# Attention output kept with channels on partitions: head sums turned to 128x8 for the reciprocal, projection per head batch without transposes

## The chip, the cores and the metric

The kernel runs on one core of a Trainium2 chip. Five engines work side by side and wait for each other by semaphores: TensorE (PE; its weight loads are listed as PEld), VectorE (DVE), ScalarE (ACT), GpSimd (POOL) and SyncE (SP), which here only issues transfers. Each engine takes its own instructions in the order in which they are written. The metric is the device time of one execution in microseconds (us). Lower is better.

## The reference

256 tokens of 192 channels go through three parts, each added to its input:

```python
x = x + L0_conv(group_norm(x))       # 12-head attention with relative position terms
t = t + L1_attn(layer_norm(t))       # 12-head causal attention
t = t + L1_ffn(layer_norm(t))        # 8 experts, the best 2 for each token
```

Both attentions end alike; head dimension 16, 12 heads:

```python
attn = softmax(scores, axis=-1)
out  = einsum('bqk,bkd->bqd', attn, v)     # per head
out  = out.reshape(tokens, 192)
return out @ proj_w + proj_b
```

## The kernel before

Everything stays in SBUF between the stages. The program is written out engine by engine, with a named semaphore for each hand-over, so the order on each engine is the order of the code. The two attention layers run through the same functions with l = 0 and l = 1; semaphores of a layer carry the prefix L0_ or L1_.

The 12 heads are worked in NB = 3 batches of BATCH = 4. For each batch TensorE computes the scores (`scores`), from which VectorE takes the negated row maxima (`maxima`, `turned`), and then for each head the transposed scores less the maximum (`scores_T(h)`, banks 4 and 5 in turn). ScalarE exponentiates each head into `PT` (line 407). `values(b)` multiplies the batch by `V`. `V` has VW = 32 columns for each head: 16 channels, a column of ones, and zeros; so four heads fill the 128 partitions of a bank, and partition 16 of each group of 32 holds the sum of the head's exponentials. VectorE copies the batch to `OS[:, b, :]` (`drained`, line 622): channels on partitions, 256 tokens along the free dimension, unnormalized.

Behind the last batch comes a chain:

1. TensorE turns `OS` with six transposes so that tokens are on partitions (line 941, semaphore `O_ps`).
2. VectorE takes the reciprocals of the 2 x 12 sums (line 634) and multiplies (line 636) into `OA`, which is `xn`.
3. TensorE turns `OA` back with four transposes (`transpose_tokens`, line 767, semaphore `OT_ps`).
4. ScalarE copies the result to `OT` (line 413).
5. TensorE projects: two halves of 96 channels, two blocks of 128 tokens (`over_channels`, lines 773 and 774, semaphore `proj_ps`). The bias rides on a row of ones in `OT`.
6. VectorE adds to the residual `xs` (line 641), and the next normalization begins.

Between these steps TensorE runs products into banks that nobody reads (`keep_warm`, line 780).

Beside the attention the expert weights are prepared. SP loads pieces of gate and up weights into two staging buffers (line 235); a piece waits until GpSimd has finished with the one two before. ScalarE casts each third of a piece to float16 (`upper`, line 339), and GpSimd subtracts this from the float32 value to get the lower half (`lower`, line 293). The places of the casts among ScalarE's own work are written out: some follow the last exponential of each batch. SP's queue at the start is: x, constants, `wqkv` of layer 0, biases, `rel`, gate/up piece 0, `wproj` of layer 0, `wqkv` of layer 1, piece 1, `wproj` of layer 1, router, first `down` group.

Of the kernel before, what the change touches and what calls it, by code (L numbers as in the profile page):

```python
# [56 lines left out]
NSPLIT = 3  # L57
NDOWN, DLEAD = 4, 2
GATE_BANKS, UP_BANKS = (0, 1), (2, 3, 7)
EARLY = 2 * 2 * 3 * DIM + 2 * 2 * DIM + GH * 2 * REL + 2 * TOKENS + TC * HEADS * VW + BATCH * 2 * TOKENS + NB * TOKENS + 12  # L60
LASTCUT = -(-NCH[-1] // 2) * CW[-1]

PIECES = [(e, 0, NCH[e] * CW[e]) for e in range(EXPERTS - 1)] + [
# [12 lines left out]


C_ID, C_M, C_MT, C_IOTA, C_OH, C_BIT, C_LT = 0, 128, 256, 384, 512, 576, 592
C_N = 656


def constants():


    p = np.arange(P)
    c = np.zeros((P, C_N), np.float32)
    c[:, C_ID:C_ID + P] = np.eye(P)
    c[:, C_M:C_M + P] = NEG * (p[None, :] > p[:, None])
    c[:, C_MT:C_MT + P] = NEG * (p[:, None] > p[None, :])
    c[:, C_IOTA:C_IOTA + P] = p[None, :]  # L90
    for t in range(TC):
        tok = t * P + p
        c[p, C_OH + t * 2 * SIDE + tok // SIDE] = 1.0
        c[p, C_OH + t * 2 * SIDE + SIDE + tok % SIDE] = 1.0
        for s in range(4):
            bit = 8 >> s
            c[:, C_BIT + s * 4 + t] = ((SIDE - 1 - tok // SIDE) & bit) > 0
            c[:, C_BIT + s * 4 + 2 + t] = ((SIDE - 1 - tok % SIDE) & bit) > 0
    lt = np.tril(np.ones((EXPERTS, EXPERTS)), -1)
    c[:, C_LT:C_LT + EXPERTS * EXPERTS] = lt.reshape(1, -1)  # L100
    return c


def hybrid_kernel(nc, x, cst_d, wqkv0_d, rel_d, wproj0_d, wqkv1_d, wproj1_d, biases_d, router_d, gateup_d, down_d, out):
    with ExitStack() as ctx:
        def sb(name, shape, dt=F32):
            return ctx.enter_context(nc.sbuf_tensor(name, shape, dt))
# [18 lines left out]
        def place(rows, *shape):  # L126

            n = int(np.prod(shape))
            got = early[0:rows, taken[0]:taken[0] + n]
            taken[0] += n  # L130
            assert taken[0] <= EARLY
            names = "abcd"[:len(shape)]
            return got.rearrange(f"p ({' '.join(names)}) -> p {' '.join(names)}", **dict(zip(names[1:], shape[1:])))

        wlin = place(HALF + 1, 2, 2 * 4 * DIM)
        wqkv = [wlin[:, :, l * 4 * DIM:l * 4 * DIM + 3 * DIM] for l in range(2)]
        wproj = [wlin[:, :, l * 4 * DIM + 3 * DIM:(l + 1) * 4 * DIM] for l in range(2)]
# [34 lines left out]
        QT, KT = (shared[0:STACK, at[i]:at[i + 1]].bitcast(F16).rearrange("p (h n) -> p h n", h=HEADS) for i in (3, 4))  # L172
        negm = sb("negm", [P, TC, P], BF16)
        negmT = sb("negmT", [P, 2, TOKENS], BF16)
        rcp = sb("rcp", [P, TC, HEADS])
        OA = xn
        OT = sb("OT", [HALF + 1, 2, TOKENS])
        gst = sb("gst", [P, 4, GROUPS])
        lst = sb("lst", [P, TC, 6])
        lmv = sb("lmv", [P, TC, 2])  # L180
# [50 lines left out]
        @block.sync  # L231
        def _(sp):
            def load_gateup(p):
                e, c0, c1 = PIECES[p]
                sp.dma_start(staged_piece(p), gateup_d[:, :, COL0[e] + c0:COL0[e] + c1]).then_inc(sem(f"gateup{p}_in"), 16)

            def load_down(g):
                c0, c1 = CH0[DOWN_GROUPS[g]], CH0[DOWN_GROUPS[g + 1]]
                sp.dma_start(wd_sb[:, c0:c1, :], down_d[:, c0:c1, :]).then_inc(sem(f"down{g}_in"), 16)

            sp.dma_start(xs[:], x.rearrange("(t p) c -> p t c", p=P)).then_inc(sem("x_in"), 16)
            sp.dma_start(cst[:], cst_d).then_inc(sem("cst_in"), 16)
            sp.dma_start(wqkv[0][0:HALF], wqkv0_d).then_inc(sem("wqkv0_in"), 16)
            sp.dma_start(wlin[HALF:HALF + 1, 1, :], biases_d).then_inc(sem("biases_in"), 16)
            sp.dma_start(wrel, rel_d).then_inc(sem("wrel_in"), 16)
            load_gateup(0)
            sp.dma_start(wproj[0][0:HALF], wproj0_d).then_inc(sem("wproj0_in"), 16)
            sp.dma_start(wqkv[1][0:HALF], wqkv1_d).then_inc(sem("wqkv1_in"), 16)
            load_gateup(1)
            sp.dma_start(wproj[1][0:HALF], wproj1_d).then_inc(sem("wproj1_in"), 16)  # L250
# [12 lines left out]
            sp.wait_ge(sem("out_done"), 16 * TC)  # L263
# [68 lines left out]
        def _(act):  # L332
# [20 lines left out]
            for l in range(2):  # L353
# [47 lines left out]
                for h in range(HEADS):  # L401
# [6 lines left out]
                    if h % BATCH == BATCH - 1:  # L408
                        for p, m in ((((2, 0), (2, 1)), ((2, 2), (3, 0)), ((3, 1), (3, 2))),
                                     (((5, 2),), ((6, 0),), ((6, 1),)))[l][b]:  # L410
                            upper(p, m)
                act.wait_ge(sem(L + "OT_ps"), 1)
                a.copy(OT[0:HALF, :, :], PS[0:HALF, 2, :].rearrange("p (c n) -> p c n", c=2)).then_inc(sem(L + "OT"), 1)
                if l == 1:
                    act.wait_ge(sem("L1_PV"), NB)
                places = (((4, 0), (4, 1), (4, 2)), ((6, 2), (7, 0), (7, 1), (7, 2)))[l]
# [71 lines left out]
        def _(dve):  # L488
# [56 lines left out]
            def attention(l):  # L545
# [79 lines left out]
                turned(0)
                for b in range(NB):
                    if b + 1 < NB:
                        maxima(b + 1)
                        turned(b + 1)
                    drained(b)  # L630

                dve.wait_ge(sem(L + "O_ps"), 1)
                on = PS[:, 0:2, 0:HEADS * VW].rearrange("p t (h e) -> p t h e", e=VW)
                link(v.reciprocal(rcp[:], on[:, :, :, HD]))
                for t in range(TC):
                    v.tensor_tensor(OA[:, t, :].rearrange("p (h d) -> p h d", h=HEADS), on[:, t, :, 0:HD],
                                    rcp[:, t, :].unsqueeze(2).broadcast_to([P, HEADS, HD]), ALU.mult).then_inc(sem(L + "OA"), 1)
# [105 lines left out]
            v.memset(OT[HALF:HALF + 1, :, :], 1.0).then_inc(sem("OT_row_set"), 1)  # L743
            dve.wait_ge(sem("x_in"), 16)
            group_norm()
            attention(0)
# [12 lines left out]
        def _(pe):  # L759
# [38 lines left out]
            for l in range(2):  # L798
# [111 lines left out]
                def values(b):  # L910
# [10 lines left out]
                                     skip_group_check=True)  # L921
                    ins.then_inc(sem(L + "PV"), 1)

                scores(0)
                pe.wait_ge(sem(L + "KT"), NB)
                keep_warm(4, (10, 8)[l])
                maxima_rows(0)
                for b in range(NB):
                    if b + 1 < NB:
                        scores(b + 1)  # L930
                    for i in range(BATCH):
                        scores_T(b * BATCH + i)
# [219 lines left out]
```

## Time and profile before

| | us |
|---|---|
| median of 3 runs | 166.19 |
| lowest and highest | 165.73, 166.94 |
| profiled execution, its own time | 165.03 |
| span of the profiled execution | 163.2 |
| PE busy in it | 144.0 (88%) |
| PEld, DVE, ACT, POOL busy | 106.7, 86.4, 89.7, 81.4 |

The span runs from the first to the last instruction; what lies around it belongs to the execution's own time. An engine's busy time is the sum of its instructions, not what the span waits for. Matmuls are pipelined, and the busy time of PE holds the filler products too.

### The profile page before, as it was taken

Reading aid. Unit: us, or ns where it says so; the run is one execution under the profiler, and the core shown is the slowest. Engines: PE = TensorE matmul, PEld = TensorE weight load, DVE = VectorE, ACT = ScalarE, POOL = GpSimd, SP = SyncE. Lnnn points to the kernel's source line nnn. Section 1 sums busy time; section 2 is a strip of 40 time slices with the busy share of each in tenths; the row PEclk is TensorE's granted clock in tenths of the full one; section 3 lists DMA queues with packets and bytes.
Section 4 is the critical chain, followed back from the end, with each engine's and each line's share of the span. In section 5 each row is a group of like instructions: output and inputs, shape, how many; then the busy total and the mean of one; then the engine's idle time right before and its main releaser. Section 6 shows DMA issues by size and latency. Waiting matters only on the chain.

```text
span 163.2 us, 4086 instructions
## 1 busy us (share of the span) xinstructions
PE 144.0 (88%) x1640; PEld 106.7 (65%) x1640; DVE 86.4 (53%) x232; ACT 89.7 (55%) x200; POOL 81.4 (50%) x83
## 2 busy tenths in 40 slices
PE   7899988896799799988897899989998999999940
PEld 3446656553456378766463447889998999999820
DVE  2540787755133246643226597876656555636451
ACT  3024397449836269558566636548655666566510
POOL 3930003956774008963753035889995555345400
PEclk9999999999999999999999999999999999999985
DMA  5999400089868900756202920000000000000001
GB/s 147 295 271 389 200 4 0 0 255 412 318 263 286 391 4 0 272 229 234 87 4 67 434 90 0 4 4 0 4 0 8 0 4 0 4 4 0 4 2 54
DMA packets 5959, 19.36 MB, mean 119 GB/s; under 512 B 465, under 2 KB 1841, under 8 KB 5426
## 3 DMA queue, kind: packets, MB, share of 16 engines
q1 hardware_dynamic: 5938, 19.08, 33.1%
q8 instruction: 14, 0.23, 0.6%
q14 instruction: 7, 0.06, 0.1%
HBM read 18.88 MB, written 0.20 MB: 117 GB/s over the span
## 4 chain that ended last, share of the span: by engine, by line
PE 65%; DVE 15%; ACT 8%; issue 3%; DMA 3%; POOL 3%; DVEq 0%; POOLq 0%; ACTq 0%
PE PS L1022 12%; PE PS L1068 8%; PE PS L780 8%; PE PS L1029 6%; PE PS L773 4%; PE PS L774 4%; ACT early L407 4%; DMA staged<-in_gateup 3%; PE PS L845 3%; PE PS L919 3%; PE PS L904 2%; PE PS L990 2%; PE PS L1078 2%; PE PS L767 2%; POOL wgu_sb L293 2%
## 5 line engine op out<-in xcount | busy, mean ns | idle before, releaser
L293 POOL TENSOR_TENSOR wgu_sb<-staged,wgu_sb 128x432 f16<-128x432 f32 (+6 forms) x21 | 35.2, 1699 | 23.5 <-ACT wgu_sb L339 14.4
L780 PE MATMUL PS<-neg 128*128 128x512 f16 x131 | 32.7, 390 | 1.2 <-POOL neg L269 1.0
L301 POOL TENSOR_TENSOR wdh<-wd_sb,wdh 120x384 f16<-120x384 f32 (+11 forms) x26 | 21.7, 846 | 15.8 <-ACT wdh L441 12.8
L692 DVE TENSOR_TENSOR sel<-PS,sel 122x256 f16<-122x256 f32 (+13 forms) x33 | 13.1, 398 | 19.5 <-ACT sel L452 19.5
L780 PEld LDWEIGHTS PS<-neg 128*128 128x128 f16 x131 | 12.6, 100 | 14.0 <-issue 1.7
L1022 PE MATMUL PS<-early,wgu_sb 128*120 128x128 f16 (+6 forms) x282 | 20.5, 222 | 0.0
L1068 PE MATMUL PS<-wdh,sel 122*128 122x192 f16 (+7 forms) x180 | 18.8, 245 | 0.8 <-DVE sel L692 0.7
L441 ACT CAST wdh<-wd_sb 120x384 f16<-120x384 f32 (+11 forms) x26 | 12.4, 480 | 11.6 <-PE PS L1068 11.6
L1022 PEld LDWEIGHTS PS<-early,wgu_sb 128*120 128x120 f16 (+6 forms) x282 | 17.9, 128 | 1.2
L339 ACT CAST wgu_sb<-staged 128x432 f16<-128x432 f32 (+6 forms) x21 | 17.4, 867 | 2.2 <-DMA staged<-in_gateup 2.2
L407 ACT ACTIVATE early<-PS 128x512 f32<-128x512 f32 (+1 forms) x24 | 12.2, 542 | 7.7 <-PE PS L907 7.7
L1068 PEld LDWEIGHTS PS<-wdh,sel 122*128 122x128 f16 (+7 forms) x180 | 14.3, 97 | 1.3 <-issue 1.1
L610 DVE TENSOR_REDUCE negm<-PS 128x4 bf16<-128x1024 f32 (+1 forms) x12 | 12.5, 1086 | 3.5 <-PE PS L877 2.2
L452 ACT CAST sel<-PS 122x256 f16<-122x256 f32 (+13 forms) x33 | 11.6, 351 | 4.8 <-DVE PS L725 3.7
L725 DVE TENSOR_TENSOR PS<-early,PS 122x256 f32<-122x256 f32 (+13 forms) x33 | 13.1, 398 | 0.8 <-ACT early L468 0.7
L904 PE MATMUL PS<-shared 112*128 112x256 f16 (+1 forms) x48 | 11.5, 262 | 1.9 <-ACT early L407 1.5
L468 ACT ACTIVATE early<-PS 122x256 f32<-122x256 f32 (+13 forms) x33 | 12.2, 371 | 0.8 <-PE PS L1031 0.8
L1029 PE MATMUL PS<-early,wgu_sb 64*120 64x128 f16 (+6 forms) x141 | 11.3, 221 | 1.5 <-DVE sel L692 1.5
L1031 PE MATMUL PS<-early,wgu_sb 64*120 64x128 f16 (+6 forms) x141 | 11.4, 222 | 0.0
L907 PE MATMUL PS<-negmT,sel 128*128 128x256 bf16 (+1 forms) x48 | 11.1, 259 | 0.0
L1029 PEld LDWEIGHTS PS<-early,wgu_sb 64*120 64x120 f16 (+6 forms) x141 | 9.0, 125 | 2.9 <-issue 1.7
L306 POOL MEMSET shared<- 128x768 f16 x2 | 1.4, 738 | 17.5 <-PE PS L845 17.5
(166 smaller groups left out, 264.6 us busy)
## 6 DMA issues: line engine op xcount, KB each, us to landing
staged<-in_gateup SPq DMA_DIRECT2D x1, 1980.0 KB, 7.5
wd_sb<-in_down SPq DMA_DIRECT2D x1, 1920.0 KB, 12.6
staged<-in_gateup SPq DMA_DIRECT2D x1, 1633.5 KB, 6.8
wd_sb<-in_down SPq DMA_DIRECT2D x1, 1536.0 KB, 10.3
staged<-in_gateup SPq DMA_DIRECT2D x1, 1344.0 KB, 6.8
staged<-in_gateup SPq DMA_DIRECT2D x1, 1281.0 KB, 5.8
shared<-in_down SPq DMA_DIRECT2D x1, 1248.0 KB, 7.9
staged<-in_gateup SPq DMA_DIRECT2D x1, 1134.0 KB, 5.7
```

The source lines that it names most:

```text
L293: g.tensor_tensor(wgateup[e][1][:, m, c0:c1], staged_piece(p)[:, m, :], wgateup[e][0][:, m, c0:c1], ALU.subtract).then_inc(sem("lower"), 1)
L301: g.tensor_tensor(wd_half[1][0:w, u % NDOWN, 0:nc_, :], wdown[e][:, j:j + nc_, :], wd_half[0][0:w, u % NDOWN, 0:nc_, :], ALU.subtract).the ...
L339: a.copy(wgateup[e][0][:, m, c0:c1], staged_piece(p)[:, m, :]).then_inc(sem("upper"), 1)
L407: a.activation(PT[:, h % BATCH, 0:n], PS[:, 4 + h % 2, 0:n], ACT.Exp).then_inc(sem(L + "PT"), 1)
L610: v.tensor_reduce(negm[:, t, cols], PS[:, 0:BATCH, t * TOKENS:t * TOKENS + keys], AX.X, ALU.max, negate=True).then_inc(sem(L + "negm"), 1)
L692: v.tensor_tensor(lower, PS[0:CW[e], UP_BANKS[u % 3], 0:nc_ * P], upper, ALU.subtract).then_inc(sem("hid_lower"), 1)
L725: v.tensor_tensor(up if n == 0 else hid[0:w, u % NPROD, 0:nc_, :].rearrange("p i n -> p (i n)"), sil[0:w, i % NH, 0:nc_, :].rearrange("p i ...
L780: mm(PS[:, bank, :], neg1[:], neg1[:].unsqueeze(1).broadcast_to([P, 4, P]), start=True, stop=True)
L904: mm(dst, KT[:, h, k * P:(k + 1) * P], QT[:, h, q0:], start=True, stop=False)
L1022: ins = mm(outs[c][m], weights[c][a][:, m], zTe[:, b, 0, e, :], start=(leads and a + b + c == 0), stop=not leads and b == 1, skip_group_ch ...
L1029: mm(outs[c][0], weights[c][a][0:REST, 2], zTe[0:REST, b, 1, e, :], start=(leads and a + b + c == 0), stop=not leads and b == 1, skip_grou ...
L1068: ins = mm(y, hid_half[a][0:w, u % NSPLIT, c, :], wd_half[b][0:w, u % NDOWN, c, :], start=first and a + b == 0, stop=last and a == 1)
```

## The change

The output of the attention is no longer turned. `OS` keeps channels on partitions; a batch is normalized there and is the weight of the projection as it stands.

- `sums(b)` (TensorE): for each block of 128 tokens a product of `OS` (weight, 128x128) with a constant 128x4 selector that picks partition 16 of each head's 32. The result is 128 tokens x (2 blocks x 4 heads).
- `inverted(b)` (VectorE): reciprocal of these 128x8 values, then a copy that repeats each 32 times into `wide` (128x256 float32, in the memory of `xn`). There is one `wide`, so batch b waits for `spread(b-1)`.
- `spread(b)` (TensorE): two products of `wide` with the identity, which bring the reciprocals back to channels on partitions, 128x256.
- `normalized(b)` (VectorE): `OS` times that, in place.
- `projected(b)` (TensorE): two products of `OS` of the batch with 128 rows of `wproj`, accumulated over the batches in bank 3. The host lays `wproj` out by batch and head, 32 rows a head, zeros for the rows that carry no channel, and the bias in the row that carries the sum of head 0, which is 1 after normalizing.

In TensorE's queue `sums(0)` and `sums(1)` stand behind `scores_T(9)`, `spread(0)` behind `scores_T(10)`, `spread(1)` behind `scores_T(11)`, then `projected(0)`, and then `values(2)`; behind it `sums(2)`, `projected(1)`, `spread(2)`, `projected(2)`. On VectorE batches 0 and 1 are inverted and normalized ahead of the drain of batch 2. The transposes, `OT`, ScalarE's copy and the fillers of the chain are gone, except those behind the projection. `wproj` is 128 rows x 576 columns in place of 96 x 384.

```diff
+C_SUM = 656
+C_N = 656 + BATCH
...
+    c[:, C_SUM:C_SUM + BATCH] = p[:, None] == np.arange(BATCH) * VW + HD
...
-        wlin = place(HALF + 1, 2, 2 * 4 * DIM)
+        wlin = place(HALF + 1, 2, 2 * 3 * DIM)
...
+        wproj = [place(P, NB, DIM) for l in range(2)]
...
-        rcp = sb("rcp", [P, TC, HEADS])
-        OA = xn
-        OT = sb("OT", [HALF + 1, 2, TOKENS])
+        inverse = sb("inverse", [P, NB, TC, BATCH])
+        wide = xn[:].rearrange("p t c -> p (t c)")[:, 0:TOKENS].rearrange("p (t h e) -> p t h e", t=TC, e=VW)
...
-            sp.dma_start(wproj[0][0:HALF], wproj0_d).then_inc(sem("wproj0_in"), 16)
+            sp.dma_start(wproj[0], wproj0_d).then_inc(sem("wproj0_in"), 16)
...
-                act.wait_ge(sem(L + "OT_ps"), 1)
-                a.copy(OT[0:HALF, :, :], PS[0:HALF, 2, :].rearrange("p (c n) -> p c n", c=2)).then_inc(sem(L + "OT"), 1)
...
+                def inverted(b):
+
+                    dve.wait_ge(sem(L + "sums"), b + 1)
+                    if b >= 1:
+                        dve.wait_ge(sem(L + "spread"), b)
+                    link(v.reciprocal(inverse[:, b].rearrange("p t h -> p (t h)"), PS[:, b, 0:TC * BATCH]))
+                    v.tensor_copy(wide, inverse[:, b].unsqueeze(3).broadcast_to([P, TC, BATCH, VW])
+                                  ).then_inc(sem(L + "inverse"), 1)
+
+                def normalized(b):
+
+                    dve.wait_ge(sem(L + "spread"), b + 1)
+                    v.tensor_tensor(OS[:, b, :], OS[:, b, :], PS[:, b, TOKENS:2 * TOKENS], ALU.mult).then_inc(sem(L + "ON"), 1)
+
                 maxima(0)
                 turned(0)
                 for b in range(NB):
                     if b + 1 < NB:
                         maxima(b + 1)
                         turned(b + 1)
+                    else:
+                        for c in range(NB - 1):
+                            inverted(c)
+                            normalized(c)
                     drained(b)
-
-                dve.wait_ge(sem(L + "O_ps"), 1)
-                on = PS[:, 0:2, 0:HEADS * VW].rearrange("p t (h e) -> p t h e", e=VW)
-                link(v.reciprocal(rcp[:], on[:, :, :, HD]))
-                for t in range(TC):
-                    v.tensor_tensor(OA[:, t, :].rearrange("p (h d) -> p h d", h=HEADS), on[:, t, :, 0:HD],
-                                    rcp[:, t, :].unsqueeze(2).broadcast_to([P, HEADS, HD]), ALU.mult).then_inc(sem(L + "OA"), 1)
+                inverted(NB - 1)
+                normalized(NB - 1)
...
+                def sums(b):
+
+                    pe.wait_ge(sem(L + "OS"), b + 1)
+                    for t in range(TC):
+                        ins = mm(PS[:, b, t * BATCH:(t + 1) * BATCH], OS[:, b, t * P:(t + 1) * P], cst[:, C_SUM:C_SUM + BATCH],
+                                 start=True, stop=True)
+                    ins.then_inc(sem(L + "sums"), 1)
+
+                def spread(b):
+
+                    pe.wait_ge(sem(L + "inverse"), b + 1)
+                    for t in range(TC):
+                        ins = mm(PS[:, b, TOKENS + t * P:TOKENS + (t + 1) * P],
+                                 wide[:, t].rearrange("p h e -> p (h e)"), ident, start=True, stop=True)
+                    ins.then_inc(sem(L + "spread"), 1)
+
+                def projected(b):
+
+                    pe.wait_ge(sem(L + "ON"), b + 1)
+                    if b == 0:
+                        pe.wait_ge(sem(f"wproj{l}_in"), 16)
+                    for t in range(TC):
+                        ins = mm(PS[:, 3, t * DIM:(t + 1) * DIM], OS[:, b, t * P:(t + 1) * P], wproj[l][:, b, :],
+                                 start=(b + t == 0), stop=(b == NB - 1), skip_group_check=True)
+                    return ins
...
                     for i in range(BATCH):
                         scores_T(b * BATCH + i)
+                        if b == NB - 1 and i == 1:
+                            sums(0)
+                            sums(1)
+                        if b == NB - 1 and i >= 2:
+                            spread(i - 2)
                     if b + 1 < NB:
                         maxima_rows(b + 1)
+                    else:
+                        projected(0)
                     values(b)
-                keep_warm(4, 3)
-
-                pe.wait_ge(sem(L + "OS"), NB)
-                for t in range(TC):
-                    for b in range(NB):
-                        ins = tr(PS[:, t, b * P:(b + 1) * P], OS[:, b, t * P:(t + 1) * P], ident)
-                ins.then_inc(sem(L + "O_ps"), 1)
-                keep_warm(4, 5)
-                transpose_tokens(OA, 2, sem(L + "OA"), sem(L + "OT_ps"))
-                keep_warm(4, 4)
...
-                for t in range(TC):
-                    ins = over_channels(PS[:, 3, t * DIM:(t + 1) * DIM], lambda c, k: OT[0:k, c, t * P:(t + 1) * P],
-                                        lambda c, k: wproj[l][0:k, c, :])
-                ins.then_inc(sem(L + "proj_ps"), 1)
+                sums(NB - 1)
+                projected(1)
+                spread(NB - 1)
+                projected(NB - 1).then_inc(sem(L + "proj_ps"), 1)
                 keep_warm(7, 13)
```

## Rows read from the trace of the kernel before

**Rows 1.** The page, chain that ended last: shares of the span by engine.

```profile
PE 65%; DVE 15%; ACT 8%; issue 3%; DMA 3%; POOL 3%; DVEq 0%; POOLq 0%; ACTq 0%
```

**Rows 2.** The chain in order of time, layer 0's tail: start, us, what.

```profile
44.31 1.07 PE PS L919 x16
...
46.14 0.67 PE PS L941 x6
...
50.78 0.57 DVE xs L641
```

**Rows 3.** The same chain, layer 1's tail.

```profile
78.60 0.86 PE PS L919 x16
...
84.86 0.57 DVE xs L641
```

**Rows 4.** Timeline of PE: start, us, engine, line, operation, out<-in, shapes, count [idle before].

```profile
42.01 0.27 PE L907 MATMUL PS<-negmT,sel 128*128 128x256 bf16 x1
42.52 0.28 PE L904 MATMUL PS<-shared 112*128 112x256 f16 x1 [0.24 <-ACT early L407]
...
43.01 0.28 PE L904 MATMUL PS<-shared 112*128 112x256 f16 x1
...
76.59 0.22 PE L907 MATMUL PS<-negmT,sel 128*128 128x128 bf16 x1
76.94 0.28 PE L904 MATMUL PS<-shared 112*128 112x256 f16 x1
```

**Rows 5.** Timeline of PE: the projection's and the router's float32 products.

```profile
49.93 0.49 PE L773 MATMUL PS<-early,OT 96*128 96x192 f32 x2
...
50.26 0.49 PE L774 MATMUL PS<-early,OT 97*128 97x192 f32 x2
...
89.87 0.36 PE L773 MATMUL PS<-wrt,xT 96*128 96x8 f32 x2
...
90.54 0.37 PE L774 MATMUL PS<-wrt,xT 96*128 96x8 f32 x2
```

**Rows 6.** VectorE: layer 1's last drain in the timeline; groups by shape (mean ns).

```profile
79.52 0.42 DVE L622 COPY early<-PS 128x256 f32<-128x256 f32 x1 [3.22 <-PE PS L919]
...
L557 DVE CAST shared<-sq 128x384 f16<-128x384 f32 x2 | 0.7, 342 | 0.0
L634 DVE RECIPROCAL rcp<-PS 128x24 f32<-128x24 f32 x2 | 0.6, 308 | 1.9 <-PE PS L941 1.9
...
L652 DVE RECIPROCAL rs<-rs 128x2 f32<-128x2 f32 x1 | 0.2, 166 | 0.0
```

**Rows 7.** Timeline of POOL around the last batch of both layers.

```profile
40.84 2.97 POOL L293 TENSOR_TENSOR wgu_sb<-staged,wgu_sb 128x625 f16<-128x625 f32 x2 [0.96 <-ACT wgu_sb L339]
45.05 3.23 POOL L293 TENSOR_TENSOR wgu_sb<-staged,wgu_sb 128x756 f16<-128x756 f32 x2 [1.24 <-ACT wgu_sb L339]
...
76.16 2.69 POOL L293 TENSOR_TENSOR wgu_sb<-staged,wgu_sb 128x1320 f16<-128x1320 f32 x1 [2.87 <-ACT wgu_sb L339]
79.80 2.69 POOL L293 TENSOR_TENSOR wgu_sb<-staged,wgu_sb 128x1320 f16<-128x1320 f32 x1 [0.95 <-ACT wgu_sb L339]
```

**Rows 8.** Timeline of POOL and DVE where small DVE operations took long.

```profile
84.46 2.70 POOL L293 TENSOR_TENSOR wgu_sb<-staged,wgu_sb 128x1320 f16<-128x1320 f32 x1 [1.97 <-ACT wgu_sb L339]
...
86.39 0.80 DVE L508 TENSOR_SCALAR lrt<-lmv 128x2 f32<-128x2 f32 x1
...
103.44 1.81 POOL L293 TENSOR_TENSOR shared<-staged,shared 128x854 f16<-128x854 f32 x1
103.70 1.57 DVE L674 TENSOR_SCALAR spot<-spot 128x16 f32<-128x16 f32 x1
105.20 0.55 POOL L301 TENSOR_TENSOR wdh<-wd_sb,wdh 106x192 f16<-106x192 f32 x1
```

**Rows 9.** The page, 40 slices of 4.08 us: TensorE's granted clock (tenths) and GB/s.

```profile
PEclk9999999999999999999999999999999999999985
...
GB/s 147 295 271 389 200 4 0 0 255 412 318 263 286 391 4 0 272 229 234 87 4 67 434 90 0 4 4 0 4 0 8 0 4 0 4 4 0 4 2 54
```

More of the change, by code:

```diff
@@ L59 @@
 GATE_BANKS, UP_BANKS = (0, 1), (2, 3, 7)
-EARLY = 2 * 2 * 3 * DIM + 2 * 2 * DIM + GH * 2 * REL + 2 * TOKENS + TC * HEADS * VW + BATCH * 2 * TOKENS + NB * TOKENS + 12
+EARLY = 2 * 2 * 3 * DIM + 2 * NB * DIM + GH * 2 * REL + 2 * TOKENS + TC * HEADS * VW + BATCH * 2 * TOKENS + NB * TOKENS + 12
 LASTCUT = -(-NCH[-1] // 2) * CW[-1]
@@ L78 @@
 C_ID, C_M, C_MT, C_IOTA, C_OH, C_BIT, C_LT = 0, 128, 256, 384, 512, 576, 592
-C_N = 656
+C_SUM = 656
+C_N = 656 + BATCH
 def constants():
@@ L133, in place @@
             return got.rearrange(f"p ({' '.join(names)}) -> p {' '.join(names)}", **dict(zip(names[1:], shape[1:])))
-        wlin = place(HALF + 1, 2, 2 * 4 * DIM)
-        wqkv = [wlin[:, :, l * 4 * DIM:l * 4 * DIM + 3 * DIM] for l in range(2)]
-        wproj = [wlin[:, :, l * 4 * DIM + 3 * DIM:(l + 1) * 4 * DIM] for l in range(2)]
+        wlin = place(HALF + 1, 2, 2 * 3 * DIM)
+        wqkv = [wlin[:, :, l * 3 * DIM:(l + 1) * 3 * DIM] for l in range(2)]
+        wproj = [place(P, NB, DIM) for l in range(2)]
         wrel = place(HALF, GH * 2 * REL)
@@ L246, in _ @@
             load_gateup(0)
-            sp.dma_start(wproj[0][0:HALF], wproj0_d).then_inc(sem("wproj0_in"), 16)
+            sp.dma_start(wproj[0], wproj0_d).then_inc(sem("wproj0_in"), 16)
             sp.dma_start(wqkv[1][0:HALF], wqkv1_d).then_inc(sem("wqkv1_in"), 16)
             load_gateup(1)
-            sp.dma_start(wproj[1][0:HALF], wproj1_d).then_inc(sem("wproj1_in"), 16)
+            sp.dma_start(wproj[1], wproj1_d).then_inc(sem("wproj1_in"), 16)
             sp.dma_start(wrt[:], router_d).then_inc(sem("wrt_in"), 16)
@@ L742, in _ @@
             v.memset(xT[HALF:HALF + 1, :, :], 1.0).then_inc(sem("xT_row_set"), 1)
-            v.memset(OT[HALF:HALF + 1, :, :], 1.0).then_inc(sem("OT_row_set"), 1)
             dve.wait_ge(sem("x_in"), 16)
@@ L932, in _ @@
                         scores_T(b * BATCH + i)
+                        if b == NB - 1 and i == 1:
[3 more added lines that the diff above has]
+                            spread(i - 2)
                     if b + 1 < NB:
                         maxima_rows(b + 1)
+                    else:
+                        projected(0)
                     values(b)
-                keep_warm(4, 3)
-                pe.wait_ge(sem(L + "OS"), NB)
-                for t in range(TC):
-                    for b in range(NB):
-                        ins = tr(PS[:, t, b * P:(b + 1) * P], OS[:, b, t * P:(t + 1) * P], ident)
-                ins.then_inc(sem(L + "O_ps"), 1)
-                keep_warm(4, 5)
-                transpose_tokens(OA, 2, sem(L + "OA"), sem(L + "OT_ps"))
-                keep_warm(4, 4)
-                pe.wait_ge(sem(L + "OT"), 1)
-                pe.wait_ge(sem("OT_row_set"), 1)
-                pe.wait_ge(sem(f"wproj{l}_in"), 16)
-                for t in range(TC):
-                    ins = over_channels(PS[:, 3, t * DIM:(t + 1) * DIM], lambda c, k: OT[0:k, c, t * P:(t + 1) * P],
-                                        lambda c, k: wproj[l][0:k, c, :])
-                ins.then_inc(sem(L + "proj_ps"), 1)
+                sums(NB - 1)
+                projected(1)
+                spread(NB - 1)
+                projected(NB - 1).then_inc(sem(L + "proj_ps"), 1)
                 keep_warm(7, 13)
@@ L1110, in halves, with by_batch @@
         return w.reshape(2, HALF, w.shape[1]).transpose(1, 0, 2)
+    def by_batch(w, bias):
+        o = np.zeros((NB, BATCH, VW, DIM), np.float32)
+        o[:, :, 0:HD] = w.reshape(NB, BATCH, HD, DIM)
+        o[0, 0, HD] = bias
+        return o.transpose(1, 2, 0, 3).reshape(P, NB, DIM)
     def padded(prefix, transposed):
@@ L1133 @@
         "rel": rel.reshape(HALF, GH * 2 * REL),
-        "wproj0": halves(f("L0_conv_proj_w")),
+        "wproj0": by_batch(f("L0_conv_proj_w"), f("L0_conv_proj_b")),
         "wqkv1": halves(f("L1_attn_Wqkv")),
-        "wproj1": halves(f("L1_attn_Wout")),
-        "biases": np.concatenate([f(n) for n in ("L0_conv_qkv_b", "L0_conv_proj_b", "L1_attn_bqkv", "L1_attn_bout")])[None],
+        "wproj1": by_batch(f("L1_attn_Wout"), f("L1_attn_bout")),
+        "biases": np.concatenate([f(n) for n in ("L0_conv_qkv_b", "L1_attn_bqkv")])[None],
         "router": halves(f("L1_ffn_router_W").T),
```

## Prediction

> **What bounds the kernel now.** I read the chain that ended last first: TensorE is on it for 65% [rows 1]. One core runs a chain of stages, so what counts is where each attention layer's last batch of heads ends and what the next layer waits for. The chain in order of time has that stretch. In layer 0 the values of the last batch (`values(2)`) start at 44.31 and the residual add, the first thing behind the projection, at 50.78: 6.47 us [rows 2]. In layer 1 it is 78.60 to 84.86, 6.26 us [rows 3]. This stretch is a chain of small steps, each waiting for the one before, with filler products (`keep_warm`) in the gaps. The change rewrites it, and also puts work ahead of it, so the timeline ahead of `values(2)` is read next: TensorE's last product of `scores_T(9)` starts at 42.01, `scores_T(10)` at 42.52 after a wait for the exponential, and `scores_T(11)` at 43.01 [rows 4]. A head's four products take about 0.45 (42.52 to 43.01 with a short wait), one 0.11. So from 42.12 to 44.31 (2.19 us) TensorE issues two heads' score products and for the rest, 1.29, it waits. Layer 1, where the last product of `scores_T(9)` starts at 76.59 and `scores_T(10)` at 76.94 [rows 4]: 76.65 to 78.60, 1.05 of it waits.
>
> **Prices.** Of float32 products with a 128-column weight and 8 moving columns there are four, the first at 89.87 and the last at 90.54: 0.22 apart, and out 0.37 after their start [rows 5]. With 192 columns they are 0.33 apart (49.93, 50.26) and 0.49 long [rows 5]. A `sums` (two products of 4 columns) is then 0.44 of TensorE, out after 0.22 + 0.37 = 0.59. A `projected` (two of 192) is 0.66, out after 0.82. A `spread` (two of 128 columns) lies between: 0.44 to 0.66; I take 0.44, out after 0.62, since the spacing falls to its 0.22 floor at about this width on a line through 192 columns (0.33, 1.7 ns a column). The transposes bound it from below, 0.67 for six, 0.11 each [rows 2].
>
> On VectorE: the drain of 128x256 is 0.42 [rows 6]; the normalizing product reads one operand from PSUM and has the same 256 columns, so 0.42. The reciprocal of 128x8 lies between 0.17 (128x2) and 0.31 (128x24) [rows 6]; on the line through both, 0.21. The copy into `wide` (128x256 float32, SBUF to SBUF, source broadcast) isn't shown: 0.42 if it runs one element a cycle like the drain, 0.28 if like the cast of 128x384 from SBUF to SBUF, which took 0.34 [rows 6], less 128 columns at that row's pace. I take 0.28, the row with the same operand places. Each hop between engines costs 0.03 to 0.06.
>
> **The tail.** From the start of `values(2)`: drain starts after 1.14 (products 1.07 [rows 2] and 0.07 behind; in layer 1 0.92, 78.60 to 79.52 [rows 3, 6]), drain 0.43, hop 0.06, `sums(2)` 0.59, hop, reciprocal 0.21, link 0.04, copy 0.28, hop, `spread(2)` 0.62, hop, product 0.42, hop, `projected(2)` 0.82, hop: 4.80 in layer 0, 4.58 in layer 1. `projected(1)` fits behind the reciprocal and copy. Against 6.47 and 6.26 each tail gains 1.67. The removed fillers give nothing of their own beyond that: they were cover for waits. ScalarE's copy of `OT` goes; the weight casts behind it wait for their transfer or for the values anyway, so no gain.
>
> **Ahead of the tail.** All of this now stands in TensorE's queue between `scores_T(9)` and `values(2)`: `sums(0)`, `sums(1)`, `spread(0)`, `spread(1)`, `projected(0)`: 4 x 0.44 + 0.66 = 2.42 us. It doesn't just fill the gaps, because it is a chain through VectorE with one `wide` buffer. `sums` run from 42.12 to 43.00, `scores_T(10)` to 43.45. Meanwhile VectorE has `sums(0)` at 42.74 and its reciprocal by 42.95, and wants the copy at 42.99. Left alone it ends at 43.27, so `spread(0)` starts at 43.45. From there: 0.62 until its result, the product of batch 0 (0.42), the reciprocal (0.21) and copy (0.28) of batch 1 with hops: `spread(1)` starts 1.66 after `spread(0)`, TensorE having only `scores_T(11)` (0.45) to do; then 0.44 and 0.66. So `values(2)` starts 2.76 after `spread(0)`: at 46.21, 1.90 late. Layer 1: `sums` from 76.65, `scores_T(10)` to 77.98, `values(2)` at 80.74, 2.14 late. `exp(11)` is done before that in both layers. Queued behind `spread(0)` on TensorE are `scores_T(11)`, so on ScalarE `exp(11)` and the weight casts, and on GpSimd their subtractions; behind VectorE's copies stands the drain of batch 2, which `values(2)` delays more. Net: layer 0 +0.23, layer 1 +0.47, together +0.7 us with copies left alone.
>
> **The copies are not left alone.** GpSimd subtracts weight halves through these stretches. In layer 0 a pair runs from 40.84 to 43.81, in layer 1 one from 76.16 to 78.85 [rows 7]. Where such an operation runs, VectorE's one-source operations from SBUF to SBUF wait: at 86.39 a 128x2 scalar operation took 0.80 and ended at 87.19, just behind GpSimd's end at 84.46 + 2.70 = 87.16; at 103.70 a 128x16 one took 1.57, to 105.27, behind GpSimd's 105.25 [rows 8]. The copy into `wide` is of this kind. Wanted at 42.99 (layer 0) and 77.52 (layer 1), it falls inside the operations named. A held one ended 0.02 to 0.03 behind GpSimd; with the 256 columns I take 0.15. So it ends at 43.96 and 79.00, `spread(0)` starts at 44.02 and 79.05, and `values(2)` at 46.78 and 81.81, 2.47 and 3.21 late.
>
> The Trainium skill's page "SBUF — State Buffer", section "Who interferes with whom", says that VectorE's copies, casts and scalar operations can use the port pair shared with GpSimd, and that whoever has it keeps it for the whole instruction. By that rule the sum is the one here; if only scalar operations were held it would be the +0.7 above. The two held rows agree with the rule, but no row shows a copy held.
>
> The copy of batch 2 meets the next pair. GpSimd's subtractions follow casts that ScalarE makes after `exp(11)`: before, 45.05 for 3.23, and 79.80 for 2.69 [rows 7]. `scores_T(11)` started at 43.01 and now at 44.46 (about 77.40, which is 76.94 and 0.46, and 79.49), so these move by 1.45 and 2.09: 46.50 to 49.73 and 81.89 to 84.58. The copy is wanted 2.50 (2.28) after `values(2)`: at 49.28 and 84.09. Both are inside; it ends at 49.88 and 84.73, 0.32 and 0.36 later than alone. At a GpSimd boundary VectorE got in at 105.27 although GpSimd's next record starts at 105.20 [rows 8]; I let it get in. The copy of batch 1 falls between the two, where GpSimd has nothing.
>
> Sum: layer 0 2.47 - 1.67 + 0.32 = +1.1; layer 1 3.21 - 1.67 + 0.36 = +1.9; together +3.0 us. Behind each tail, normalization, projections and experts hang on it and move along. SP's last `down` load, which waits for layer 1's `values(2)`, and the casts into `shared` start some 3 us later; their users are the last expert's products, at the end of the pass.
>
> **Transfers.** `wproj` grows from 96 to 128 rows and from 384 to 576 columns: 0.15 MB more each, in SP's queue ahead of gate/up piece 1, the second layer's `wqkv`, the router and the first `down`. At the 271 to 389 GB/s of those slices [rows 9] that is 0.4 to 0.5 us each. The queues are empty in slices 6 to 8, from about 20 us [rows 9]; half a microsecond fits in there, and the pieces that wait behind are first cast or multiplied later still: nothing.
>
> **Rivals.**
> 1. The copies aren't held (the broadcast source keeps them off that path). For it: no row shows a copy held. Against it: two held rows of one-source operations. Then +0.7, or +1.2 if each exposed copy is 0.42: median 166.9 to 167.4, inside 1%. Chance 0.20.
> 2. Faster: `spread` and `sums` stream like the transposes at 0.11, and VectorE's steps hide behind them. The tail gains 1.67 a layer, so it is over 1% faster only if `values(2)` is less than 0.85 late in each layer. The work would be 8 x 0.11 + 0.66 = 1.54, less gaps of 1.29 and 1.05: 0.25 and 0.49 late, -2.6 us, median 163.6. Against it: the 8-column rows, which are ordinary float32 products with a full weight, at 0.22, and the one buffer. Chance 0.06.
> 3. GpSimd wins the boundary in layer 1's tail: the next subtraction is again 2.69 long, so +5.7, median 171.9. One row speaks against it. Chance 0.08.
> 4. TensorE's clock falls without the fillers. It stays at its full level up to slice 38 and falls only as the last products thin out [rows 9]; the new gaps are about a microsecond each. If it fell to 1.2 GHz in layer 1's tail, the float32 work there (about 2 us) would take twice as long: +5, median 171.2. Chance 0.06.
>
> **The numbers.** The profiled execution took 165.03, 1.16 under the median of 166.19 of the runs shown; +3.0 is 168.0 on it, and 169.2 on the median. That case has 0.60. Its own bounds: copies of batch 2 free (-0.7), or `spread` at 0.66 (+0.22 for each of the three on the path, six in all, +1.3): 168.5 to 170.5. The range takes in rival 1: 166.3 to 171.1, leaving out 2, 3 and 4 (0.20). A measurement here can tell about 1% (1.7 us) from no change. Over 1% faster: rival 2, 0.06. Within: rival 1 and a little of the forecast, 0.22. Slower: 0.72.
>
> **What would show it.** `wide`'s first copy in each layer lasting about a microsecond or more and ending with GpSimd's subtraction; `values(2)` near 46.8 and 81.8; the tail from there under 5.2 us; `sums` 0.44 apart. I am wrong if the copies take 0.3 to 0.4 beside a running GpSimd, or if `values(2)` is under a microsecond late.

## The result, and the profile after

The changed kernel took 170.12 us (median of four runs, lowest 169.16) where the kernel before, measured with it, took 165.96: a ratio of 1.0235 [1.0178, 1.0292], in brackets its 95% interval. Here and below a ratio leaves out runs over 1.5% above the fastest of their kernel, which a median counts: of the changed kernel that is one run, 244.14 at a granted clock of 0.56, and the other three have a median of 169.65. The kernel is slower by about 4 us. The profiled execution took 169.16 (span 167.4), against 165.03 and 163.2 before.

The page of the kernel after: the busy times, the granted clock in 40 slices of 4.19 us, and the shares of the chain that ended last.

```profile
PE 146.2 (87%) x1652; PEld 110.7 (66%) x1652; DVE 90.9 (54%) x243; ACT 88.8 (53%) x198; POOL 81.4 (49%) x83
...
PEclk9999999999999999999599999999999999999985
...
PE 63%; DVE 18%; ACT 6%; issue 4%; DMA 3%; POOL 3%; DVEq 0%; POOLq 0%; ACTq 0%
```

Against [rows 1] VectorE's share of the chain has risen from 15% to 18%. And the clock row has a 5 where [rows 9] had a 9: from 79.5 to 83.7 us, which is the last batch of layer 1.

Now the stretch that [rows 2 to 4] showed before. TensorE's timeline after; L939 is `sums`, L947 `spread`, L957 `projected`, L930 `values`. Here and in the other timelines rows between those shown are left out.

```profile
42.23 0.95 PE L939 MATMUL PS<-cst,early 128*128 128x4 f32 x8
44.12 0.71 PE L947 MATMUL PS<-cst,xn 128*128 128x128 f32 x4 [0.47 <-DVE xn L629]
45.79 0.71 PE L947 MATMUL PS<-cst,xn 128*128 128x128 f32 x4 [0.51 <-DVE xn L629]
46.34 0.82 PE L957 MATMUL PS<-early 128*128 128x192 f32 x4
47.08 1.07 PE L930 MATMUL PS<-early 128*32 128x256 f32 x16
51.35 0.92 PE L957 MATMUL PS<-early 128*128 128x192 f32 x4 [0.52 <-DVE early L635]
80.13 1.13 PE L947 MATMUL PS<-cst,xn 128*128 128x128 f32 x4 [0.92 <-DVE xn L629]
82.22 1.22 PE L947 MATMUL PS<-cst,xn 128*128 128x128 f32 x4
84.20 0.86 PE L930 MATMUL PS<-early 128*32 128x256 f32 x16
```

VectorE's timeline after; `xn` is the memory that `wide` lies in, L629 the copy into it, L653 the residual add.

```profile
42.77 0.21 DVE L628 RECIPROCAL inverse<-PS 128x8 f32<-128x8 f32 x1 [0.88 <-PE PS L939]
43.02 1.05 DVE L629 COPY xn<-inverse 128x256 f32<-128x256 f32 x1
45.44 0.29 DVE L629 COPY xn<-inverse 128x256 f32<-128x256 f32 x1
49.59 0.48 DVE L629 COPY xn<-inverse 128x256 f32<-128x256 f32 x1
52.31 0.55 DVE L653 TENSOR_TENSOR xs<-xs,PS 128x384 f32<-128x384 f32 x1 [1.01 <-PE PS L957]
78.58 1.50 DVE L629 COPY xn<-inverse 128x256 f32<-128x256 f32 x1
81.87 0.29 DVE L629 COPY xn<-inverse 128x256 f32<-128x256 f32 x1
86.49 0.29 DVE L629 COPY xn<-inverse 128x256 f32<-128x256 f32 x1
89.02 0.55 DVE L653 TENSOR_TENSOR xs<-xs,PS 128x384 f32<-128x384 f32 x1 [1.01 <-PE PS L957]
```

GpSimd's timeline after, the rows that answer to [rows 7].

```profile
40.95 2.96 POOL L294 TENSOR_TENSOR wgu_sb<-staged,wgu_sb 128x625 f16<-128x625 f32 x2 [0.97 <-ACT wgu_sb L340]
46.70 5.14 POOL L294 TENSOR_TENSOR wgu_sb<-staged,wgu_sb 128x756 f16<-128x756 f32 x3 [2.79 <-ACT wgu_sb L340]
77.24 2.68 POOL L294 TENSOR_TENSOR wgu_sb<-staged,wgu_sb 128x1320 f16<-128x1320 f32 x1 [2.87 <-ACT wgu_sb L340]
83.90 5.43 POOL L294 TENSOR_TENSOR wgu_sb<-staged,wgu_sb 128x1320 f16<-128x1320 f32 x2 [3.97 <-ACT wgu_sb L340]
```

The same copy takes 0.29, 0.48, 1.05 or 1.50. The long ones end just behind GpSimd: 43.02 + 1.05 = 44.07 against 40.95 + 2.96 = 43.91, and 80.08 against 79.92.

The clock needs the windows of layer 1: start:end, length, busy time (and instructions) of PE, PEld, DVE, ACT, POOL, then the granted clock, DMA share and GB/s.

```profile
78.00:79.00 1.00, 1.00 (x13) 0.97 (x12) 0.63 (x2) 0.43 (x1) 1.00 (x1) 1.00 1.05 427
79.00:80.00 1.00, 0.21 (x4) 0.04 (x1) 1.00 (x1) 0.49 (x1) 0.93 (x1) 1.00 0.51 205
80.00:81.00 1.00, 0.87 (x4) 0.86 (x5) 0.08 (x1) 0.00 (x0) 0.00 (x0) 0.63 0.00 0
81.00:82.00 1.00, 1.00 (x8) 0.67 (x5) 0.67 (x3) 0.00 (x0) 0.00 (x0) 0.50 0.00 0
...
84.00:85.00 1.00, 1.00 (x18) 0.42 (x16) 0.00 (x0) 0.00 (x0) 1.00 (x1) 1.00 0.06 16
```

From 79 to 80 TensorE is busy 0.21 of 1.00, waiting for the held copy (VectorE 1.00). When it starts again the grant falls to 0.50, that is 1.2 GHz, and stays there until about 83.5. So the two `spread` cost 1.13 and 1.22 here and 0.71 in layer 0.

The ledger in us, against the same instructions before:

| | layer 0 predicted | measured | layer 1 predicted | measured |
|---|---|---|---|---|
| `values(2)` later | +2.47 | +2.77 | +3.21 | +4.51 |
| `values(2)` to residual add | -1.35 | -1.24 | -1.31 | -1.44 |
| LayerNorm behind the add | 0 | -0.44 | 0 | -0.29 |
| sum | +1.1 | +1.09 | +1.9 | +2.78 |

Layer 1's `values(2)` starts 84.20 - 78.60 = 5.60 later; 1.09 of it came from layer 0. The sums make 3.87, and the last residual add of the kernel is 3.86 later. The rest of the profiled difference, 0.26, lies behind that add or outside the span and wasn't traced to a place.

### The profile page after: what moved, and what is told of

Read it like the earlier page. It is cut to its first block, busy times and chain, and to the rows that moved or that the text cites. A ratio compares the mean times of both kernels' runs of the same rounds, so it can differ in the third digit from the quotient of the medians.

```text
span 167.4 us, 4123 instructions
## 1 busy us (share of the span) xinstructions
PE 146.2 (87%) x1652; PEld 110.7 (66%) x1652; DVE 90.9 (54%) x243; ACT 88.8 (53%) x198; POOL 81.4 (49%) x83
## 4 chain that ended last, share of the span: by engine, by line
PE 63%; DVE 18%; ACT 6%; issue 4%; DMA 3%; POOL 3%; DVEq 0%; POOLq 0%; ACTq 0%
PE PS L1053 11%; PE PS L1099 7%; PE PS L1060 6%; PE PS L791 4%; PE PS L784 3%; PE PS L785 3%; DMA staged<-in_gateup 3%; PE PS L947 3%; PE PS L856 3%; PE PS L930 3%; PE PS L957 2%; DVE xn L629 2%; ACT early L408 2%; PE PS L1021 2%; PE PS L1109 2%
## 5 line engine op out<-in xcount | busy, mean ns | idle before, releaser
L791 PE MATMUL PS<-neg 128*128 128x512 f16 x107 | 26.7, 395 | 1.2 <-POOL neg L270 1.0
L791 PEld LDWEIGHTS PS<-neg 128*128 128x128 f16 x107 | 10.5, 101 | 12.1 <-issue 1.5
```

What stands on the lines that cost most here:

```text
L791: mm(PS[:, bank, :], neg1[:], neg1[:].unsqueeze(1).broadcast_to([P, 4, P]), start=True, stop=True)
```

## The experiments

The theory: of the +3.87, the copies held by GpSimd are the largest part, the chain with one `wide` ahead of `values(2)` is next, and a clock that falls behind the long hold comes on top; the new tail itself is a gain. The rivals: the copy is slow by itself (it broadcasts), the new work ahead of `values(2)` is too much however it is arranged, or the missing fillers are to blame throughout. The kernel before took 165.46 beside four of them (copies from PSUM, the gap filled, two buffers, GpSimd made to wait) and 165.51 beside the other four.

**Copies that GpSimd can't hold.** The reciprocals stay in PSUM, and the copy reads them there.

```diff
-link(v.reciprocal(inverse[:, b].rearrange("p t h -> p (t h)"), PS[:, b, 0:TC * BATCH]))
-v.tensor_copy(wide, inverse[:, b].unsqueeze(3).broadcast_to([P, TC, BATCH, VW])
+link(v.reciprocal(PS[:, b, 16:16 + TC * BATCH], PS[:, b, 0:TC * BATCH]))
+v.tensor_copy(wide, PS[:, b, 16:16 + TC * BATCH].rearrange("p (t h) -> p t h", t=TC).unsqueeze(3).broadcast_to([P, TC, BATCH, VW])
```

> Edit: the reciprocals stay in PSUM, so the copy into `wide` reads PSUM. Theory (the copies of batch 0 are held by GpSimd, and the gap that this opens in layer 1 lets TensorE's clock fall): the copies take 0.42 everywhere, GpSimd running or not. Layer 0: `spread(0)` 0.6 us earlier than in the changed kernel, 0.13 lost on batch 1's slower copy: -0.5. Layer 1: `spread(0)` 1.07 earlier, and the clock stays at its full level, so the 4.07 us from `spread(0)` to `values(2)` come down to the 2.96 of layer 0 and 0.13: -1.9. Together about -2.4, so some 1.8 us above the kernel before (ratio 1.011). Rival A (the broadcast copy is slow when first used, whatever GpSimd does): it stays near 1 us, ratio 1.025. Rival B (the clock falls because the fillers are gone, not because of the held copy): copies 0.42 but layer 1's spread still near 1.1, ratio about 1.017.

Measured: 167.18 us, 1.0098 [1.0065, 1.0131]. VectorE's and GpSimd's timeline of this kernel, with TensorE's row of layer 0's last projection:

```profile
41.05 2.96 POOL L294 TENSOR_TENSOR wgu_sb<-staged,wgu_sb 128x625 f16<-128x625 f32 x2 [0.97 <-ACT wgu_sb L340]
43.12 0.42 DVE L629 COPY xn<-PS 128x256 f32<-128x256 f32 x1
77.68 2.69 POOL L294 TENSOR_TENSOR wgu_sb<-staged,wgu_sb 128x1320 f16<-128x1320 f32 x1 [2.87 <-ACT wgu_sb L340]
79.03 0.42 DVE L629 COPY xn<-PS 128x256 f32<-128x256 f32 x1
...
50.92 1.42 PE L957 MATMUL PS<-early 128*128 128x192 f32 x4 [0.52 <-DVE early L635]
```

Both copies ran inside a GpSimd subtraction and took 0.42. The broadcast is the same, only the source moved, so it is GpSimd and not the broadcast that makes the copy long. Of the 2.35% lost, 1.4 points go with it. They include the clock loss of layer 1, where `spread` is back at 0.71. The last row is a new loss in layer 0: those four products take 1.42 here and took 0.92 in the changed kernel. The granted clock was 0.60 from 51 to 52 and 0.50 in the next two us, in a tail that had fillers before the change.

**The hold kept, the gap behind it filled.** Filler products stand ahead of layer 1's `spread(0)`.

```diff
 if b == NB - 1 and i >= 2:
+    if l == 1 and i == 2:
+        keep_warm(7, 4)
     spread(i - 2)
```

> Edit: four filler products ahead of layer 1's `spread(0)`, in the gap of about 1 us in which TensorE waits for the held copy. Theory: the held copy stays at 1.5 us, but the clock stays at its full level, so from `spread(0)` to `values(2)` of layer 1 it is about 3 us in place of 4.07: -1.1 on the changed kernel, ratio about 1.018. If the clock has another cause than this gap, layer 1's spread stays at 1.1 us and the ratio at 1.025.

Measured: 168.36 us, 1.0194 [1.0109, 1.028]. VectorE's and TensorE's timeline (L791 is `keep_warm`), layer 1:

```profile
78.25 1.50 DVE L629 COPY xn<-inverse 128x256 f32<-128x256 f32 x1
...
78.72 1.02 PE L791 MATMUL PS<-neg 128*128 128x512 f16 x4
79.81 0.71 PE L947 MATMUL PS<-cst,xn 128*128 128x128 f32 x4
82.77 0.86 PE L930 MATMUL PS<-early 128*32 128x256 f32 x16
```

The copy is held as before, but the clock stays full: from `spread(0)` to `values(2)` it is 2.96, as in layer 0, where the changed kernel had 84.20 - 80.13 = 4.07. The totals' intervals overlap; the stage shows that the clock cost 1.11 there. That such a gap always brings the clock down isn't shown, as the next kernel tells.

**Two `wide` buffers, copies still held.** Both batches are inverted before the first is normalized; the second buffer lies in the memory of `sq`.

```diff
-if b >= 1:
-    dve.wait_ge(sem(L + "spread"), b)
+if b >= 2:
+    dve.wait_ge(sem(L + "spread"), b - 1)
...
 for c in range(NB - 1):
     inverted(c)
+for c in range(NB - 1):
     normalized(c)
```

> Edit: two `wide` buffers, and VectorE inverts batches 0 and 1 before it normalizes either, so that batch 1's reciprocals no longer wait for `spread(0)`. Theory (the work ahead of `values(2)` costs more than its TensorE time because it is a chain through one buffer): `spread(1)` starts right behind `scores_T(11)`, some 0.7 to 0.8 us earlier in each layer; the copies of batch 0 are held as before. About -1.5, ratio about 1.016. Rival (only the TensorE time of the products ahead of `values(2)` counts): no change, ratio 1.025.

Measured: 169.57 us, 1.0216 [1.0145, 1.0286]: on the total, inconclusive. The timeline says why: TensorE's `spread(0)` and `values(2)` of layer 0, VectorE's copies of batch 2, then of layer 1 `spread(0)`, the windows around it, and `projected(2)`.

```profile
43.89 0.71 PE L948 MATMUL PS<-cst,xn 128*128 128x128 f32 x4 [0.48 <-DVE xn L629]
46.08 1.07 PE L931 MATMUL PS<-early 128*32 128x256 f32 x16
...
48.58 1.26 DVE L629 COPY xn<-inverse 128x256 f32<-128x256 f32 x1
...
84.44 1.24 DVE L629 COPY xn<-inverse 128x256 f32<-128x256 f32 x1
...
79.90 0.71 PE L948 MATMUL PS<-cst,xn 128*128 128x128 f32 x4 [0.92 <-DVE xn L629]
79.00:80.00 1.00, 0.10 (x1) 0.10 (x1) 0.97 (x3) 0.49 (x1) 0.70 (x1) 1.00 0.39 157
80.00:81.00 1.00, 1.00 (x11) 0.96 (x12) 0.64 (x2) 0.00 (x0) 0.00 (x0) 1.00 0.00 0
...
86.96 1.65 PE L958 MATMUL PS<-early 128*128 128x192 f32 x4 [0.51 <-DVE early L635]
```

`values(2)` starts 2.19 behind `spread(0)` where the changed kernel has 2.96, so the chain through one buffer cost 0.77. But then batch 2's copy comes earlier as well, further from the end of a subtraction, and takes 1.26 and 1.24 (0.48 and 0.29 in the changed kernel). In layer 1's tail the clock falls too: `projected(2)` takes 1.65 where the changed kernel has 0.92.

These rows also limit what the filled gap shows. TensorE waits 0.92 for the held copy here, as it did in the changed kernel, and is busy only 0.10 from 79 to 80; yet the granted clock stays at 1.00 and `spread(0)` takes 0.71. So the gap came before the fall in the changed kernel, and filling it went with a full clock, but the same gap doesn't bring the clock down every time. What decides it stays open.

**Two buffers and copies from PSUM.** The two edits above in one kernel.

> Edit: copies that read PSUM and two `wide` buffers together. With two buffers alone `values(2)` came 0.7 to 0.8 us earlier in each layer, but the copy of batch 2 then stood 1.25 us behind GpSimd and gave it back. Theory: with copies that are not held the gain stays: -1.6 us on the variant with one buffer, ratio 1.000. Rival (what the buffers gain is lost elsewhere in any case): ratio 1.010.

Measured: 165.58 us, 0.9989 [0.9953, 1.0025]. With nothing to be held the buffer's gain stays: 1.1 points against the PSUM copies alone. In the profiled execution the clock still fell once, in layer 1's tail (0.50 from 84 to 87).

**GpSimd made to wait.** Its subtraction beside batch 0's copy may start only after `spread(0)`; the copies are those of the change.

```diff
+if (p, m) in ((3, 0), (6, 0)):
+    pool.wait_ge(sem(f"L{p // 6}_spread"), 1)
```

> Edit: GpSimd's subtraction that ran beside the first copy into `wide` (first third of piece 3 in layer 0, of piece 6 in layer 1) waits until `spread(0)` is done; copies and TensorE's queue stay as they are. Theory: the copies of batch 0 take 0.29; layer 0 -0.6, layer 1 -1.2 and the clock's 1.1: -2.5 to -2.9 less what the later casts cost, ratio 1.008 to 1.012. Rival A (the copy is slow of itself): stays at 1 us or more, ratio 1.025. A held copy may reappear for batch 1 or 2, where the moved subtractions now run.

Measured: 176.50 us (170.70 to 178.15, too wide for a ratio): a miss. The timelines of VectorE and GpSimd, of an execution that took 177.15:

```profile
42.84 0.29 DVE L631 COPY xn<-inverse 128x256 f32<-128x256 f32 x1
44.53 1.25 DVE L631 COPY xn<-inverse 128x256 f32<-128x256 f32 x1
...
81.56 5.38 POOL L296 TENSOR_TENSOR wgu_sb<-staged,wgu_sb 128x1320 f16<-128x1320 f32 x2 [5.42 <-PE PS L949]
82.09 2.31 DVE L631 COPY xn<-inverse 128x256 f32<-128x256 f32 x1
```

Batch 0's copy is free, 0.29, with its source in SBUF: a second proof that GpSimd was the holder. But the subtraction that was moved away now holds batch 1's copy, 1.25 and 2.31, and batch 2's copies take 0.72 and 2.43. Every step in this stretch has another copy behind it, so moving GpSimd here only moved the hold, and in this execution the clock fell too: `spread(1)` takes 1.22 behind the held copy in each layer. How much of the total each of these is wasn't worked out.

**The fillers of the kernel before taken out.** The three `keep_warm` of the old tail go, nothing else.

> Edit: the kernel before without the three groups of fillers (3, 5 and 4 products) in its tail; nothing else. This takes out one part of the change by itself. Theory (the fillers hold the clock, and the change drops them): the clock falls in a tail and the kernel is 0.5 to 2 us slower, ratio 1.003 to 1.012. Rival (they only fill waits): ratio 0.998 to 1.000.

Measured: 168.34 us, 1.0145 [1.0084, 1.0207]. Windows of layer 0's tail, in the columns used above:

```profile
46.00:48.00 2.00, 0.95 (x7) 0.71 (x8) 0.93 (x3) 0.00 (x0) 2.00 (x2) 1.00 0.81 325
48.00:50.00 2.00, 1.33 (x7) 1.08 (x8) 0.00 (x0) 1.44 (x3) 0.29 (x1) 0.66 0.28 42
50.00:52.00 2.00, 2.00 (x8) 1.83 (x8) 0.00 (x0) 0.82 (x1) 1.89 (x1) 0.50 0.87 316
```

TensorE is busy 0.95 of 2.00, then the grant falls, to 1.2 GHz at the end. A product of the old projection took 0.64 on the chain there, where [rows 5] have 0.33. So the old fillers were worth about 2.4 us (0.0145 x 165.51). This tail shows 1.35 of it: from the drain to the residual add it took 6.68 us, and 5.33 with the fillers; the rest wasn't traced.

**Fillers in the new tail.** To the kernel with PSUM copies: `keep_warm(7, 3)` ahead of `spread(1)`, `keep_warm(4, 2)` ahead of `sums(2)` and of `projected(2)`.

> Edit: the copies that read PSUM, and filler products in the three waits of the tail that the changed kernel left empty (three ahead of `spread(1)`, two ahead of `sums(2)`, two ahead of `projected(2)`). In the profile of the variant without them the clock still fell once, in layer 0's tail, where `projected(2)` took 1.42 in place of 0.92. Theory: with fillers the clock stays at its full level and 0.5 to 0.9 us come back: ratio 1.005. If the fallen clock is rare or costs nothing that counts: ratio 1.010 as without the fillers.

Measured: 166.98 us, 1.0077 [1.0042, 1.0112]. The clock is full in all slices but the last, layer 0's `projected(2)` is back at 0.92, and the mean granted clock of all seven executions is 0.986 to 0.990 (0.974 to 0.992 without fillers). But the ratio can't be told from the 1.0098 without them. That the fillers pay there isn't shown.

**The new work put into the old waits.** Two buffers and PSUM copies, and another order: batch 0 is summed and inverted a batch earlier, and of the last batch's new work all but one `sums` and one `spread` go behind `values(2)`. VectorE's `inverted` and `normalized` follow the same order.

```diff
 for i in range(BATCH):
     scores_T(b * BATCH + i)
     if b == NB - 1 and i == 1:
-        sums(0)
         sums(1)
-    if b == NB - 1 and i >= 2:
-        spread(i - 2)
 if b + 1 < NB:
     maxima_rows(b + 1)
-else:
-    projected(0)
+if b == 1:
+    sums(0)
+if b == NB - 1:
+    spread(0)
 values(b)
...
+spread(1)
 sums(NB - 1)
-projected(1)
+projected(0)
 spread(NB - 1)
+projected(1)
 projected(NB - 1)
```

> Edit: the same steps in another order, with two `wide` buffers and copies that read PSUM. `sums(0)` moves to batch 1 (behind its row maxima), only `sums(1)` and `spread(0)` stay ahead of `values(2)`, and `spread(1)` and `projected(0)` go behind it, where TensorE waits for VectorE. Theory (the new tail is shorter than the old one; the change loses because its first two batches delay `values(2)`): `values(2)` starts about where it did before (0 to 0.3 us late), the tail is 5.1 to 5.3 us against 6.47 and 6.26, so about -1 us a layer, ratio 0.987 (0.982 to 0.994). Rival (the new tail is itself no shorter): ratio 1.00 or more.

Measured: 162.72 us, 0.9841 [0.9801, 0.9881]: faster than both kernels. Timelines of TensorE (`values(2)`) and VectorE:

```profile
44.29 1.07 PE L932 MATMUL PS<-early 128*32 128x256 f32 x16 [0.24 <-ACT early L408]
49.46 0.56 DVE L655 TENSOR_TENSOR xs<-xs,PS 128x384 f32<-128x384 f32 x1 [1.01 <-PE PS L959]
50.99 1.16 DVE L507 TENSOR_SCALAR lrt<-lmv 128x2 f32<-128x2 f32 x1
...
77.60 0.86 PE L932 MATMUL PS<-early 128*32 128x256 f32 x16
82.56 0.55 DVE L655 TENSOR_TENSOR xs<-xs,PS 128x384 f32<-128x384 f32 x1 [1.01 <-PE PS L959]
```

`values(2)` of layer 0 starts at 44.29, where the kernel before had 44.31 [rows 2], and waits for the exponential again and not for the new work. The tails are 5.17 and 4.96 against 6.47 and 6.26: 1.30 saved in each, 2.6 together. The last residual add comes 2.30 earlier (82.56 for 84.86), as 0.30 is lost again between the two tails, where one hold is left: a LayerNorm operation of 0.17 took 1.16. Against the same buffers and copies in the change's order (0.9989) the new order is worth 1.5 points. So the change's own tail is a gain; what lost time was where its other half stood.

## Why the prediction was right or wrong

The direction was right, and the size about right: 169.2 was forecast and 170.12 came, inside the range. Not every step was right, and part of the closeness is luck. `values(2)` was 1.6 later in sum than the working had it (0.30 and 1.30), and 0.73 came back behind the adds, where it had nothing.

- **`values(2)` becomes late because a chain through VectorE stands ahead of it.** Right, and shown by the two-buffer kernels and the last one. `sums(0)` started at 42.23 where 42.12 stood in the working, `values(2)` of layer 0 at 47.08 for 46.78.
- **The copies are held.** Right for batch 0: shown by the PSUM source and by the moved subtraction. They ended 0.16 behind GpSimd where 0.15 was taken, and a free one took 0.29 where 0.28 was. The Trainium skill's page "SBUF — State Buffer", section "Who interferes with whom", which the prediction weighed, states that the engine that has the shared ports keeps them for its whole instruction, and adds that an operation with at most one SBUF input outside the two-port modes doesn't contend. The copy from PSUM, 0.42 beside a running GpSimd, agrees. Rival 1, copies not held, priced +1.2 us with copies of 0.42; made true by the first experiment it measured 0.0098 x 165.46 = +1.6.
- **The sizes.** The reciprocal was 0.21, as worked out, and two `sums` took 0.81 (42.23 to 43.04) for 0.88. `spread` was mis-sized: it held TensorE for 0.55 (45.79 to 46.34) where 0.44 was taken between bounds of 0.44 and 0.66. The 0.44 came from a line through zero and the 192-column row; a line through both rows, 8 and 192 columns, gives 0.29 a product, 0.58 for two. `projected(0)` held TensorE for 0.74 (46.34 to 47.08) for 0.66. From `spread(0)` to `spread(1)` it was 1.67, as forecast (1.66), so these two sizes, 0.11 and 0.08, make the 0.20 by which layer 0's 2.96 passes the forecast 2.76. Without its holds each tail was 0.24 longer than worked out, most of it `spread`'s result (after 0.71 for 0.62) and `projected`'s (0.92 for 0.82). That the tails still came out within 0.13 is luck: batch 2's copies were held for less.
- **"The removed fillers give nothing of their own beyond that: they were cover for waits."** This step failed. The kernel before without them lost 1.45%, and its clock fell in layer 0's tail. The changed kernel lost clock as well, 1.11 us in layer 1, a term that the sum put at nothing. Rival 4, a falling clock, had only 0.06, and had the place wrong: in the profiled execution it fell not in the tail but ahead of `values(2)`, behind the gap of the held copy, where the kernel before had no fillers to remove. The prediction had that gap in its own numbers (TensorE has nothing to do while the copy is held) and didn't connect the two. Without this loss the measured 3.87 would have been about 2.8. In the profiles of three variants (copies from PSUM, two buffers, both) the clock fell in a tail, as rival 4 has it.
- **Batch 2's copies meet the next subtraction.** Right in layer 0, though for 0.19 and not 0.32. Wrong in layer 1: `values(2)` came another 1.3 late, and the copy came at 86.49, when the subtraction had 0.1 left (83.90 + 2.69 = 86.59), and took its free 0.29. VectorE did get in between two subtractions, as the prediction let it (rival 3 fell): the copy at 49.59 ended at 50.07 inside a run of GpSimd that lasts to 51.84.
- **What the working didn't have: 0.73 came back behind the adds.** In layer 1 it is the hold that [rows 8] show at 86.39 (0.80); in the changed kernel GpSimd was done by then (89.33) and the operation took 0.17, which won 0.29, as a wait of 0.37 for ScalarE appeared behind it. In layer 0 the LayerNorm's wait between two VectorE operations shrank by 0.44; its cause was not tried and stays open.
- **Transfers cost nothing.** Nothing speaks against it: the first new product started 0.11 later than forecast.

## What to carry to other kernels

Work that is moved ahead of a critical instruction is priced by its chain of dependencies, not by its busy time: here 2.65 us of products, with 1.29 us of waits to take some of them, made layer 0's `values(2)` 2.8 late (about 0.6 of it through the held copy), and in another order, with two buffers and copies from PSUM, not late at all. A VectorE copy between places in SBUF cost here what was left of GpSimd's instruction; with its source in PSUM it cost its own 0.42. And before filler products are removed, look for gaps of TensorE that the new order leaves, and price the float32 products behind them at the lower clock as well.

## What the runs showed of the hardware that was not expected

- The clock was lost behind short waits too, but not behind each of them. From 79 to 80 TensorE did 0.21 us of work at the full grant, and the work that followed got 1.2 GHz; in the kernel without fillers the grant fell behind two microseconds with 0.95 of work. With two buffers it stayed full behind the same wait of 0.92, and in layer 0 of the changed kernel, where `spread` waited 0.47 and 0.51, as well.
- Executions of one kernel differ in this. Of the ten with two buffers and PSUM copies, five had a mean granted clock of 0.974 to 0.976 and took 166.2 us on average, and five 0.984 to 0.988 and 164.9. The three executions of the changed kernel behind its ratio had 0.966 to 0.974, so the profiled one wasn't alone in its lower clock; where the others lost it isn't shown.
- The broadcast copy is faster from SBUF (0.29) than from PSUM (0.42) when GpSimd is idle, but only the PSUM one keeps its time beside GpSimd.
- Removing one hold made the next: in two of the experiments a copy that came earlier, or a subtraction that came later, met a new partner and took 1.2 to 2.4 us.
